# Zero-filled bias matmuls and an earlier context copy in a fused adaLN attention and MoE kernel

### Which function is being tuned?

```python
h = _layernorm(x) * (1 + ca) + sa
qkv = h @ Wqkv_w.T + Wqkv_b
a = jnp.einsum('bthd,bshd->bhts', q, k)
ctx = jnp.einsum('bhts,bshd->bthd', a, v)
...
gh = (g - mean) * jax.lax.rsqrt(var + EPS)          # group norm of each head
ctx = (gh * gn_w + gn_b)                            # the "normalised context"
x = x + ga * (ctx @ out_w.T + out_b)                # projection, its bias, the gate
h = _layernorm(x) * (1 + cb) + sb
x = x + gb * moe(h)                                 # 8 experts, top 2, 256 -> 1024 -> 256
```

### What was edited?

The two operand tiles of the bias matmul grow from 2 to 128 rows (partitions); rows 2 to 127 are zero. GpSimd zeroes `gao` at the start, VectorE zeroes `both` before it writes the two rows of ones, and the load of `gao` waits for the zeroing. In ScalarE's step, the copy of the normalised context into `gT` moves ahead of `first_norm(i + 2)`.

```diff
-        gao = sb("gao", [2, B, D], F32R, stack=att)
-        both = sb("both", [2, P], F32R, stack=att)
+        gao = sb("gao", [P, B, D], F32R, stack=att)
+        both = sb("both", [P, P], F32R, stack=att)
...
-            sp.dma_start(gao[:, :, :].bitcast(F32), gaoscr).then_inc(gao_ld, 16)
+            sp.wait_ge(gao_z, 1)
+            sp.dma_start(gao[0:2, :, :].bitcast(F32), gaoscr).then_inc(gao_ld, 16)
...
                         second_norm(i - 1, q)
+                if cur:
+                    act.wait_ge(gn_r, i + 1)
+                    for h in range(KH):
+                        act.activation(gT[:, h, :], ps[2 + h][:, :], ACT.Identity, bias=gns[:, 1, h:h + 1],
+                                       scale=gns[:, 0, h:h + 1]).then_inc(gT_r, 1)
                 if cur and nx2:
                     first_norm(i + 2)
                 if last and i == B:
...
-                if cur:
-                    act.wait_ge(gn_r, i + 1)
-                    for h in range(KH):
-                        act.activation(gT[:, h, :], ps[2 + h][:, :], ACT.Identity, bias=gns[:, 1, h:h + 1],
-                                       scale=gns[:, 0, h:h + 1]).then_inc(gT_r, 1)
...
-            dve.tensor_copy(both[:, :], c("ones")[0:2, :])
+            dve.memset(both[:, :].bitcast(F32), 0.0).then_inc(ini, 1)
+            dve.wait_ge(ini, 2)
+            dve.tensor_copy(both[0:2, :], c("ones")[0:2, :])
             dve.tensor_copy(tokf[:, :], c("token")).then_inc(ini, 1)
-            dve.wait_ge(ini, 2)
+            dve.wait_ge(ini, 3)
...
             pool.memset(spare[:, 0:1], 0.0).then_inc(hf_r, 4)
+            pool.memset(gao[:, :, :].bitcast(F32), 0.0).then_inc(gao_z, 1)
```

More of the change, by code:

```diff
@@ L244, in adaln_moe_kernel @@
         gv_l, gv_r = sem("gv_l"), sem("gv_r")
-        gao_ld, o_ps, x1_r, x1_st = (sem(n) for n in ("gao_ld", "o_ps", "x1_r", "x1_st"))
+        gao_z, gao_ld, o_ps, x1_r, x1_st = (sem(n) for n in ("gao_z", "gao_ld", "o_ps", "x1_r", "x1_st"))
         ln2_l, bn2, xn2_r, md_l, h2_r = (sem(n) for n in ("ln2_l", "bn2", "xn2_r", "md_l", "h2_r"))
```

### What does the profiler show before the change?

One profiled execution on the slowest core, in us unless ns is written; L12 is line 12 of the kernel. 1 busy time (PEld: TensorE's weight loads), 2 busy tenths in 40 slices (PEclk: granted clock), 3 DMA queues, 4 the chain that ended last, 5 costly groups with the idle time before them and its releaser, 6 DMA issues.

```text
span 858.9 us, 18025 instructions
## 1 busy us (share of the span) xinstructions
PE 795.0 (93%) x5944; PEld 739.3 (86%) x5945; DVE 487.0 (57%) x1350; ACT 364.2 (42%) x782; POOL 329.4 (38%) x357
## 2 busy tenths in 40 slices
PE   5999999985479999999999999999999999999993
PEld 3867777754379999998999999899999999999993
DVE  4667777767755456445545744564474465444442
ACT  3444444524344355335434534454363354433441
POOL 1222555546632343225224432532344222343441
PEclk9999999996589999999999999999999999999997
DMA  9501222232663236224522722462263212232231
GB/s 354 190 2 44 95 93 93 94 114 93 225 195 76 50 69 178 42 58 105 135 61 38 193 49 49 83 169 49 50 184 53 57 35 49 38 51 49 38 54 19
DMA packets 42915, 78.87 MB, mean 92 GB/s; under 512 B 6770, under 2 KB 26810, under 8 KB 42626
## 3 DMA queue, kind: packets, MB, share of 16 engines
q0 software_dynamic: 17664, 26.66, 16.5%
q1 hardware_dynamic: 18308, 32.97, 12.0%
q10 hardware_dynamic: 6912, 18.88, 7.3%
HBM read 54.96 MB, written 24.31 MB: 92 GB/s over the span
## 4 chain that ended last, share of the span: by engine, by line
PE 80%; DVE 6%; issue 4%; ACT 2%; POOL 2%; DMA 1%; DVEq 0%; SPq 0%; ACTq 0%; POOLq 0%
PE ps L570 42%; PE ps L583 21%; PE ps L528 4%; PE ps L511 3%; PE ps L608 2%; PE ps L553 2%; POOL xg L1182 2%; PE ps L526 1%; DVE st L830 1%; PE ps L477 1%; ACT xn L658 1%; PE ps L459 1%; PE ps L624 1%; DMA xg<-kv,slot_last 1%; DMA rows<-xg 1%
## 5 line engine op out<-in xcount | busy, mean ns | idle before, releaser
L570 PE MATMUL ps<-xhi,whi 128*128 128x256 f32 x1024 | 211.0, 288 | 9.1 <-issue 9.1
L570 PE MATMUL ps<-xlo,whi 128*128 128x256 f32 x1024 | 206.3, 283 | 0.0
L570 PE MATMUL ps<-xhi,wlo 128*128 128x256 f32 x1024 | 205.7, 282 | 0.0
L774 ACT ACTIVATE sg<-ps 128x256 f32<-128x256 f32 x256 | 98.4, 384 | 235.1 <-PE ps L570 225.6
L1092 DVE TENSOR_TENSOR hf<-ps,sg 128x256 f32<-128x256 f32 x256 | 108.5, 424 | 146.7 <-ACT sg L774 138.9
L570 PEld LDWEIGHTS ps<-xhi,whi 128*128 128x128 f32 x1024 | 158.5, 191 | 10.9 <-issue 10.7
L1084 DVE TENSOR_TENSOR hlo<-hf,hhi 128x256 fp32r<-128x256 f32 x256 | 108.6, 424 | 100.2 <-ACT hhi L761 100.2
L570 PEld LDWEIGHTS ps<-xlo,whi 128*128 128x128 f32 x1024 | 158.6, 190 | 0.0
L570 PEld LDWEIGHTS ps<-xhi,wlo 128*128 128x128 f32 x1024 | 158.5, 191 | 0.0
L761 ACT ACTIVATE hhi<-hf 128x256 fp32r<-128x256 f32 x256 | 106.8, 417 | 89.5 <-DVE hf L1092 88.5
L583 PE MATMUL ps<-whi,hlo 128*128 128x256 f32 x512 | 144.7, 283 | 0.0
(11 more groups left out here) (181 smaller groups left out, 933.1 us busy)
## 6 DMA issues: line engine op xcount, KB each, us to landing
raw<-we ACTq DMA_DIRECT2D x48, 384.0 KB
rows<-xg SPq DMA_DIRECT2D x36, 256.0 KB, 2.8
raw<-we SPq DMA_DIRECT2D x16, 384.0 KB
out<-X SPq DMA_DIRECT2D x8, 512.0 KB, 4.4
modb<-modscr SPq DMA_DIRECT2D x8, 384.0 KB, 3.9
X<-x SPq DMA_DIRECT2D x1, 2560.0 KB, 18.5
xg<-padt SPq DMA_DIRECT2D x8, 266.0 KB, 3.2
X<-x SPq DMA_DIRECT2D x3, 512.0 KB, 11.9
```

The lines of the kernel that those rows point to most:

```text
L570: mm = pe.matmul(ps[f % 4][:, o:o + BLK], a[:, at:at + P], b_[:, k, :], start=(k == 0 and a is hi and b_ is xhi), stop=(k == KH - 1 and b_ ...
L774: act.activation(sg[:, f % 2, :], ps[f % 4][:, 0:BLK], ACT.Silu).then_inc(sg_r, 1)
```

### How long did it take before?

| quantity | value |
|---|---|
| time, median of 3 (range) | 856.75 us (855.09 to 856.92) |
| the profiled execution's own time | 860.55 us |
| span of the profiled execution | 858.9 us |
| TensorE busy | 795.0 us, 93% of the span |
| VectorE busy | 487.0 us, 57% |
| ScalarE busy | 364.2 us, 42% |
| GpSimd busy | 329.4 us, 38% |
| TensorE busy in 90 to 110 us (attention loop) | 19.19 of 20 us, granted clock 1.00 |
| TensorE busy in 190 to 210 us (last attention steps) | 12.79 of 20 us, granted clock 0.71 |
| TensorE busy in 210 to 230 us (handover to the experts) | 7.27 of 20 us, granted clock 0.54 |

### What was expected?

The prediction took TensorE to bound the attention stage; 3.3 us from the gT wait plus about 4.5 us from the bias matmuls made 7.8 us less, so 849.3 us, with a range of 845 to 854.5 us.

### Faster or slower?

Run time went down by 1.6%.

The kernel with the change takes 842.64 us (median of 4 executions, 840.62 to 844.8), the kernel before 855.99 us beside it (median of 4, 855.09 to 856.92). The ratio is 0.9844, with a 95% interval of 0.9816 to 0.9872: about 13.3 us less. The forecast was 849.3 us, from 845 to 854.5, so the direction held and the gain came out larger than the range allowed.

The account below looks back on a forecast made before the run.

Parts of the forecast that it names:

- the zero rows were priced at about 4.5 us: Bias matmuls of the projection: 32 of them cheaper with 128 rows, 3 to 6 us on TensorE's path, summed as about 4.5.
- The earlier copy: Before the projection: gT ready about 2 us earlier removes TensorE's 0.83 us wait, four times, 3.3 us in all.
- no new wait: After the projection: xn ends no later than gT did before, TensorE wants it some 5.5 us later, so nothing new waits.
- 0.1 to 0.19 us less each: Each bias matmul: with 128 rows its weight load is hidden behind the matmul ahead, saving 0.1 to 0.19 us.
- all that the bias cost: Projection: a 2-row bias matmul costs 0.31 us, from its start to the next matmul's.
- its new price: Projection: a 128-row bias matmul of 256 columns costs about 0.12 us, from full matmuls 0.23 us apart for 512 columns.
- the first of these two: Bias matmul in the projection: the short one's own weight load isn't hidden behind the matmul ahead, 0.1 to 0.19 us each.
- the end did swallow a little: End of attention, where VectorE, ScalarE and the scatters bind and the clock is low: may swallow a little of 7.8 us.
- a lower clock that sets in a step earlier: Last attention steps: 18 us more TensorE work stretches by 0.55, some 10 us, kernel about 859 us; chance of slower 0.05.
- The zeroing: Start of the kernel: the zeroing falls while the first loads are under way and should cost nothing.

### Why was the prediction right in direction and too small?

The main cause of the 13.3 us is the zero rows: with them alone the kernel took 847.05 us against 856.63, 9.6 us less, while the earlier copy into gT alone gave 2.6 us (853.99). The two parts add up: from the first projection to the last, the traces show 9.1 us less with the zero rows alone, 3.9 with the order alone, and 13.1 with both. The time fell out of the range because the zero rows were priced at about 4.5 us and brought about twice that.

**The earlier copy: right.** The prediction read four waits of 0.83 us for gT in the loop and priced them at 3.3 us. With only ScalarE's order changed these waits were gone and 2.6 us came off (between 1.7 and 3.7). xn, now behind gT, was ready 5.5 us before TensorE transposed it there (132.25 against 137.78 us), and 3.1 us before with the whole change (128.09 against 131.16), so no new wait came there.

**The bias matmul: half of the mechanism, and too small a size.** The step that failed is the estimate of "0.1 to 0.19 us less each", which was to come from the short matmul's own weight load alone. The prediction took 0.31 us, the distance from a 2-row bias matmul's start to the next matmul's, as all that the bias cost, and 0.12 us as its new price. The new price was right: a group of the projection with 128 rows (the bias and two gT products, which show as four records) takes 0.98 us, and the four gT records, 0.215 us apart, account for 0.86. But the old price was 1.37 - 0.86 = 0.51 us, not 0.31, since the matmul's neighbours were held up too: in the trace before, the four gT records of a group took 1.06 us from the first one's start to the next bias matmul (113.18 to 114.24), in place of 0.86. The load path stood idle for 0.33 us between a gT product's loads and the 2-row load behind them, so that load started only with its own matmul; and the 128-row load behind it started only with the gT product that needed it (both at 113.18). The prediction had the first of these two and left the second out. The loss is 0.39 us for each bias matmul at the full clock; 32 of them would be 12.5 us, in place of the 3 to 6 forecast, and 9.6 us came off with the zero rows alone. The distance that the prediction read could not have shown it: with 128 rows the gT product still starts 0.31 us behind the bias matmul (127.16 to 127.47). The distance that shows it was in the trace before: two bias matmuls in a row started 1.37 us apart (112.87 to 114.24).

**What the 0.39 us is.** It is the price of going from 128 rows to fewer and back, not of a 2-row matmul as such. With the 2-row matmuls put next to each other in pairs, so that the row count changes half as often, the projection took 4.70 us, midway between 5.39 (apart) and 4.02 (128 rows). With the tiles filled to 64 rows it took 5.39 us, as with 2. Of the three row counts tried (2, 64 and 128) only the neighbours' 128 was cheap; that the bias matmul's number format differs from theirs (fp32r beside f32) cost nothing there, since with 128 rows it takes the 0.12 us that its 256 columns take among matmuls of its own format (512 columns in 0.23 us). The Trainium skill, page "TensorEngine Tiling (Array Packing)", section "Key Properties", says that changing the tiling mode drains TensorE. It does not say that an operand with fewer rows is such a change, and no run here shows that it is; if it is, the 0.39 us for the way there and back, once for a pair as for a single one, would fit. Whether those 0.39 us are two weight loads that are no longer hidden (0.18 and 0.19 us long in the records, which would fit) or a drained array that happens to last as long, these runs don't tell apart.

**What was given back.** From the first projection's start to the last one's there are seven projections at 1.56 us (4 x 0.39; from step 0 to 1 and from 5 to 6, where nothing else holds TensorE, the traces show 1.54: 1.37 within the projection, 5.39 to 4.02, and 0.17 ahead of its first bias matmul) and four waits of 0.83 us, 14.2 us together. The trace shows 13.1 us, and nearly all of the missing 1.1 us lies in the loop, which came down by 2.05 us a step (23.09 to 21.04) in place of 2.39. TensorE alone needs 20.4 us a step, as the stretch from the loop's last projection to the first one behind it shows (147.32 to 167.74 us, start to start), and in the loop it now waits now and then, once 0.38 us for gT (at 147.32). What seems to come next behind TensorE is a ring of the other engines. Any chain from one step to the next is as long as the step; what counts is how little slack this one has left. GpSimd's timeline after the change, from one batch's first scatter to the next batch's:

```profile
109.77 1.07 POOL L1186 DMA_INDIRECT xg<-h,slot  x1 [5.17 <-DVE h L965]
...
119.08 0.97 POOL L1186 DMA_INDIRECT xg<-h,slot  x1 [0.30 <-issue]
120.09 0.26 POOL L1166 TENSOR_SCALAR ve<-mv 128x8 f32<-128x8 f32 x1
...
122.38 0.20 POOL L1172 TENSOR_TENSOR nm<-nm,rs 128x8 f32<-128x8 f32 x1 [0.18 <-POOL rs L1168]
...
130.84 1.07 POOL L1186 DMA_INDIRECT xg<-h,slot  x1 [5.17 <-DVE h L965]
```

ScalarE's timeline in it, the second norm:

```profile
122.71 2.08 ACT L659 ACTIVATE h<-X,nm,rs 128x256 f32 x4 [0.94 <-POOL nm L1172]
```

VectorE's, the modulation of its rows, the end of the routing, and the addition into X:

```profile
124.97 1.79 DVE L1024 TENSOR_TENSOR h<-h,modb 128x1024 f32<-128x1024 f32 x1
...
129.82 0.19 DVE L965 TENSOR_TENSOR h<-wt 128x32 f32<-128x32 f32 x1
129.94 1.36 DVE L1040 TENSOR_TENSOR X<-ps,X 128x512 f32 x2
```

GpSimd issues eight scatters (109.77 to 120.05), only then forms the factors of the norms (to 122.58); ScalarE's second norm waits 0.94 us for them, VectorE modulates its rows and ends the routing, and with that GpSimd's next scatter may start at 130.84, 21.07 us after the first. Before the change there was slack in it: the factors were ready at 126.37 us and ScalarE began its second norm only at 128.04, without waiting for them. The link from ScalarE to VectorE is not the tight one in every step: here VectorE was itself busy until 125.05 with an operation that had waited 0.29 us for TensorE, while ScalarE was done at 124.79; in the next step VectorE waited 0.38 us for ScalarE (at 145.88). VectorE's addition into X comes behind it, at 129.94, when TensorE's first half of the projection is long done (before, VectorE waited for TensorE there, 2.05 us in the second addition of a step). That this ring sets the step is a reading of the trace and not shown; no run took it away.

**The end of attention and the clock.** The last projection, partly at the lower clock (granted clock 0.50, or 1.2 GHz, in 195 to 200 us before; 0.54 on average in 185 to 190 after), gave 2.5 us (8.58 to 6.06 us from its start to the transposes). From its start to the first expert matmul the traces show 36.67 us before and 35.52 after, 1.15 us less, so about 1.4 us of that went again. Most of it is GpSimd once more: its norm factors for the last batch start 12.17 us behind the projection's start before and 10.70 after, only 1.47 us earlier. Its timeline after the change, at the norm factors of the last batch:

```profile
195.58 0.96 POOL L1186 DMA_INDIRECT xg<-h,slot  x1 [0.30 <-DVE nm L839]
196.57 0.26 POOL L1166 TENSOR_SCALAR ve<-mv 128x4 f32<-128x4 f32 x1
```

The same place in GpSimd's timeline before:

```profile
207.24 0.96 POOL L1182 DMA_INDIRECT xg<-h,slot  x1 [0.30 <-issue]
210.06 0.23 POOL L1162 TENSOR_SCALAR ve<-mv 128x4 f32<-128x4 f32 x1 [1.86 <-DVE nm L838]
```

Before, GpSimd was through with its scatters and waited 1.86 us for VectorE's statistics; after, the statistics are there at 195.47 us, but a scatter holds GpSimd until 196.54. So the end did swallow a little, as the prediction said. The way it named to slower, a lower clock that sets in a step earlier, didn't come: the clock fell at the same place of the program.

**The start.** The zeroing (1.8 us on GpSimd) cost nothing that shows: with it, the first norm's statistics began at 5.64 us (zero rows alone) and 5.56 us (filled to 64 rows), against 5.44 us before, and with the zero rows alone the first projection started at 42.96 us against 43.05 before. In the profiled run after the change the statistics began at 6.57 us, because the first input landed later; the two runs with the zeroing don't show that delay, so the 1.06 us by which its first projection starts later than before is not put down to the change. From the first projection to the first expert matmul the traces thus show 13.1 + 1.15, or 14.2 us less; the two profiled executions are 15.8 us apart because the expert stage, which the change does not touch, took 2.6 us less in the second, and the start 1.06 us more.

### What carries over to other kernels?

Price a small matmul between large ones by the distance between two equal places of the repeating group, not by the distance to its next neighbour: the neighbours are held up too (1.37 against 0.98 us a group here, while the distance to the next neighbour was 0.31 us in both). Give it the row count of its neighbours by zero rows, or where that is not possible put the small ones side by side, which took half of the loss away here. And after TensorE's share of a loop step shrinks, look for the ring through the other engines that is next: here the trace, though no run, points to one through GpSimd, ScalarE and VectorE that took about 0.3 us of the 2.4 us gained in a loop step.

### What did the runs show that was not expected?

Filling to 64 rows brought nothing (5.39 us a projection, as with 2 rows); 128 rows brought all of it, and nothing between was tried. Two 2-row matmuls side by side cost no more extra time than one, 0.39 us. And the matmul that became cheaper has the longer record: 467 against 382 ns.
